# Entry into the tile loop of a routed block: fewer landings waited for, addresses ahead of the wait, first layer ahead of the second transpose, nine idle products

## What was changed

Five things change. Chunks 1 and 2 are dispatched without a wait for earlier landings; chunk 3 waits for chunks 0 to 2 as before; chunk 4 waits for chunk 3 as before, and once more in its middle for the landings of its first half. SyncE reads the addresses of the first four tiles as soon as the table is there, before it waits for the rows, and then issues the four fetches one behind the other. TensorE does the first layer of tile 0 ahead of the transpose of tile 1, and VectorE the relu of tile 0 ahead of the copy of tile 1. Nine 128x128 products of the identity with itself go into the PSUM bank of the transposes, behind the wait for the tables and ahead of the first transpose; nobody reads them.

```diff
+            def address(q):
+                return sp.value_load(tile_row[0:1, bass.ds(q, 1)], min_val=0, max_val=E * REGION - P)
+
+            def fetch(q, k):
+                at = address(q)
+                sp.wait_ge(xt_done, q - DEPTH + 1)
+                sp.wait_ge(dst_ready, q - DEPTH + 1)
                 sp.dma_start(xg[:, k, :], x_rows[bass.ds(at, P), :]).then_inc(x_in[k], 16)
 
-            for q in range(QE):
-                fetch(q, q % DEPTH, q // DEPTH, 0)
+            sp.wait_ge(tiles_ready, 1)
+            first_at = [address(q) for q in range(DEPTH)]
+            sp.wait_ge(dispatched[0], 16 * K2 * CHUNKS[NCH - 1][0])
+            for q, at in enumerate(first_at):
+                sp.dma_start(xg[:, q, :], x_rows[bass.ds(at, P), :]).then_inc(x_in[q], 16)
+            for q in range(DEPTH, QE):
+                fetch(q, q % DEPTH)
...
                 if c == 0:
                     pool.wait_ge(tags_ready, 1)
                     pool.wait_ge(pads_out, 16)
-                else:
-
+                if c == NCH - 2:
                     pool.wait_ge(dispatched[0], 16 * K2 * t0)
                 for t in range(t0, t0 + n):
+                    if c == NCH - 1 and t == t0:
+                        pool.wait_ge(dispatched[0], 16 * K2 * t0)
+                    if c == NCH - 1 and t == t0 + n // 2:
+                        pool.wait_ge(dispatched[1], 16 * K2 * (n // 2))
...
             copy_xt(0, 0)
-            copy_xt(1, 1)
             relu_low(0, 0, 0)
             relu_low(0, 0, 1)
+            copy_xt(1, 1)
...
             pe.wait_ge(by_q_ready, 2)
+            for _ in range(IDLE):
+                nc.tensor.matmul(ps_x[:, 0:P], ident, ident, start=True, stop=True)
             turn_x(0, 0, 0)
+            up(0, 0)
             turn_x(1, 1, 0)
-            up(0, 0)
```

More of the change, by code:

```diff
@@ L33 @@
 DIAG_FROM = 12
+IDLE = 9
 GROUPS = ((0, 4), (4, 4), (8, 4), (12, 2), (14, 2))
@@ L307, in _ @@
             sp.dma_start(b2_sb[:, :], b2[:, :]).then_inc(w_in, 16)
[L309 to L316, removed]
-                sp.dma_start(xg[:, k, :], x_rows[bass.ds(at, P), :]).then_inc(x_in[k], 16)
-            for q in range(QE):
-                fetch(q, q % DEPTH, q // DEPTH, 0)
+            def address(q):
[4 more added lines that the diff above has]
+                sp.wait_ge(dst_ready, q - DEPTH + 1)
+                sp.dma_start(xg[:, k, :], x_rows[bass.ds(at, P), :]).then_inc(x_in[k], 16)
+            sp.wait_ge(tiles_ready, 1)
[5 more added lines that the diff above has]
+                fetch(q, q % DEPTH)
             sp.wait_ge(tiles_ready, 2)
@@ L324, in _ @@
                 for k in range(DEPTH):
-                    fetch(DEPTH * i + k, k, i, 0)
+                    fetch(DEPTH * i + k, k)
             for q in range(DEPTH * (Q // DEPTH), Q):
-                fetch(q, q % DEPTH, Q // DEPTH, 0)
+                fetch(q, q % DEPTH)
             for k in range(DEPTH):
```

## The computation

```python
def attn(h):                       # h: (8, 256, 128), 8 heads of 16
    fl, fr = heads(h @ Wl.T), heads(h @ Wr.T)
    score = (leaky(fl) @ att_l)[..., :, None] + (leaky(fr) @ att_r)[..., None, :]
    ctx = softmax(score) @ fr
    return layernorm(h + merge(ctx) @ Wf.T) * gamma + beta

def ffn(t):
    probs = softmax(t @ Wr + br)
    topv, topi = top_k(probs, 2)
    gate = sum(one_hot(topi, 16) * topv[..., None], axis=-2)
    y = einsum('bseh,ehm->bsem', relu(einsum('bsd,edh->bseh', t, W1) + b1), W2) + b2
    return einsum('bse,bsem->bsm', gate, y)

x = layernorm(h + attn(h))
x = layernorm(x + ffn(x))
```

## Baseline

| | before |
|---|---|
| median of 3 executions | 197.83 us (197.09 to 199.14) |
| profiled execution | 196.8 us, span 195.0 us |
| busy: PE | 156.6 us (80%) |
| busy: DVE, ACT, POOL | 107.2, 103.0, 90.2 us |
| idle of POOL ahead of the dispatches (L529), mostly for landings of x_rows | 27.0 us |
| idle of PE ahead of the loop's transposes (L1098), for xg | 8.3 us |
| mean granted clock of TensorE | 0.855 |

### Profiler output for the unedited kernel

The page is one execution under the profiler, slowest core; times in us unless marked ns, Lnnn a source line. Parts: engine busy times, 40 slices in busy tenths (PEclk is TensorE's granted clock), DMA queues, the critical chain, the costliest instruction groups (busy, mean ns, idle before and its releaser), DMA issues.

```text
span 195.0 us, 4884 instructions
## 1 busy us (share of the span) xinstructions
PE 156.6 (80%) x1104; PEld 136.6 (70%) x1105; DVE 107.2 (55%) x548; ACT 103.0 (53%) x278; POOL 90.2 (46%) x100
## 2 busy tenths in 40 slices
PE   0979958995646640799999999999999999992960
PEld 0427447661535640799999999999999999952950
DVE  0224699767586530456656566666657565610381
ACT  2273585534820221256566778778787778520083
POOL 3069321608484774765454545545464545540000
PEclk9999995557655555589999999999999999999798
DMA  4799999991011111332222211221122121007614
GB/s 150 213 312 160 292 429 408 421 395 54 27 56 41 44 55 42 95 84 75 81 58 64 59 57 33 63 80 56 54 62 66 54 76 54 0 2 230 204 54 161
DMA packets 16301, 23.98 MB, mean 123 GB/s; under 512 B 2800, under 2 KB 11640, under 8 KB 15136
## 3 DMA queue, kind: packets, MB, share of 16 engines
q1 hardware_dynamic: 13472, 19.36, 31.7%
q0 software_dynamic: 2528, 4.24, 6.2%
q10 hardware_dynamic: 288, 0.23, 0.4%
HBM read 17.48 MB, written 7.32 MB: 127 GB/s over the span
## 4 chain that ended last, share of the span: by engine, by line
PE 54%; DMA 15%; POOL 12%; issue 6%; DVE 6%; ACT 3%; SPq 2%; POOLq 0%; DVEq 0%; ACTq 0%
PE bank L1110 23%; PE bank L1122 21%; POOL x_rows L529 10%; DMA x_rows<-x_rows,slot 7%; PE bank L1098 3%; DMA con<-consts 3%; PE bank L1153 2%; DMA ht_sb<-h_t 2%; DMA h_sb<-y_rows 2%; PE bank L1157 2%; ACT h_beta L479 1%; POOL leaky L506 1%; DMA xg<-x_rows 1%; DVE bst L613 1%; DMA y_rows<-yo,dst 1%
## 5 line engine op out<-in xcount | busy, mean ns | idle before, releaser
L540 POOL DMA_INDIRECT y_rows<-yo,dst x47 | 46.1, 982 | 42.7 <-DVE yo L806 41.0
L1110 PE MATMUL bank<-xt,w_now 128*128 128x128 f32 x376 | 52.0, 283 | 0.1
L1122 PE MATMUL bank<-w_sb,hid 128*128 x376 | 49.8, 276 | 0.0
L1110 PEld LDWEIGHTS bank<-xt,w_now 128*128 128x128 f32 x376 | 47.3, 198 | 0.7 <-issue 0.3
L1122 PEld LDWEIGHTS bank<-w_sb,hid 128*128 128x128 f32 x376 | 46.1, 194 | 0.0
L443 ACT ACTIVATE hid<-bank,by_q 128x128 f32<-128x128 f32 x94 | 29.4, 363 | 31.6 <-PE bank L1110 31.5
L529 POOL DMA_INDIRECT x_rows<-x_rows,slot x32 | 31.5, 985 | 27.0 <-DMA x_rows<-x_rows,slot 12.2
L806 DVE TENSOR_TENSOR yo<-bank,b_sb 128x128 f32<-128x128 f32 x47 | 13.7, 291 | 32.2 <-PE bank L1122 32.1
L796 DVE TENSOR_SCALAR hid<-bank,by_q 128x128 f32<-128x128 f32 x94 | 30.2, 346 | 2.1 <-PE bank L1110 1.4
L438 ACT ACTIVATE w_now<-w_sb 128x512 f32 x47 | 29.4, 627 | 1.9 <-issue 1.7
L1098 PE MATMUL bank<-par,xg 128*128 128x128 f32 x47 | 13.3, 284 | 8.3 <-DMA xg<-x_rows 8.3
(11 more groups left out here) (147 smaller groups left out, 203.3 us busy)
## 6 DMA issues: line engine op xcount, KB each, us to landing
w_sb<-w SPq DMA_DIRECT2D x8, 1024.0 KB, 16.4
xg<-x_rows SPq DMA_DIRECT2D x47, 65.0 KB, 1.8
x_rows<-pad_rows SPq DMA_DIRECT2D x1, 1040.0 KB, 10.3
ht_sb<-h_t SPq DMA_DIRECT2D x4, 256.0 KB, 4.0
h_sb<-h SPq DMA_DIRECT2D x4, 256.0 KB, 5.4
b_sb<-b SPq DMA_DIRECT2D x1, 1024.0 KB, 26.7
h_sb<-y_rows SPq DMA_DIRECT2D x4, 256.0 KB, 5.1
ht_sb<-y_rows SPq DMA_DIRECT2D x4, 256.0 KB, 5.7
```

The source lines that it names most:

```text
L540: nc.gpsimd.indirect_dma_start(y_rows[:, :], bass.IndirectOffsetOnAxis(ap=dst[:, q:q + 1], axis=0), yo[:, q % DEPTH, :], None, bounds_chec ...
L1110: ins = nc.tensor.matmul(ps_h[half][:, (c % 2) * P:(c % 2 + 1) * P], w1_now[:, k % 2, c * P:(c + 1) * P], xt[:, k % 2, :], start=True, sto ...
L1122: ins = nc.tensor.matmul(ps_y[k % 2][:, 0:D], hid[:, k % 2, c, :], w2_sb[:, bass.ds(e * F + c * P, P)], start=c == 0, stop=c == FC - 1)
```

## On the chip

Change in run time: -2.2%.

| | before | after |
|---|---|---|
| median of 10 executions each, side by side | 197.72 us (196.03 to 199.14) | 193.87 us (191.07 to 196.04) |
| ratio, with its 95% interval | | 0.978 (0.9732 to 0.9828) |
| profiled execution, span | 196.8 us, 195.0 us | 193.77 us, 191.9 us |
| idle of POOL ahead of the dispatches, what ended most of it | 27.0 us, landings 12.2 | 25.1 us, slots 11.1 |
| idle of PE ahead of the loop's transposes | 8.3 us, for xg | 0.5 us, for xt |

A forecast was written before the change was run, and what follows sets the result against it. It took GpSimd's dispatches, a fetch, then gapless TensorE to set the end. Tile 0's second layer ending at 79.6 instead of 84.6 us, with the loop unchanged, gave 5.0 us less: 193.0 us, range 191.3 to 195.2.

The forecast's parts named there:

- rows that land about 3.4 us sooner: GpSimd dispatches: chunk 2 starts at about 47.6 instead of 50.99 us, so first fetches' rows land near 71.3 instead of 74.66.
- the second fetch leave a few tenths after the rows were there: Fetches of tiles 0 and 1, no longer behind address reads: the second had left over 2 us after the rows.
- nine of them end 3.9 us behind the tables: TensorE ahead of tile 0's transpose: nine idle products at the half clock take 3.9 us, until about 75.3 us.
- a cost of 1.7 us of waiting: Tile 0 can be in SBUF at about 73.6 us but waits 1.7 us for the nine products, until about 75.3.
- the clock rise 4.3 us after they began: TensorE's clock rises some 4.3 us after gapless work begins; counted from 71.4 us, near 75.7.
- the forecast stretch of 8.3 us: Tables end at 71.33 us; tile 0's second layer ends at 79.6 instead of 84.6.
- The rival outcome: Gaps around tiles 0 and 1 keep the half clock some 10 us, tile 8 stalls: 199 us; slower by over 1%, 0.03.
- the added wait in the middle of the last chunk: Chunk 4 on GpSimd: 3 us of added wait ends it near 85 us, before tile 8 needs it near 89.

## Afterwards

### Why the prediction was right, and where its terms were off

**The main cause is that GpSimd no longer waits for landings between the first chunks.** The forecast said 193.0 us, 5.0 us less, and most of it from rows that land about 3.4 us sooner. (The kernel before stood at 197.83 us then, so that 5.0 less is 192.8.) The kernel took 193.87 us, 3.85 less, ratio 0.978 (0.9732 to 0.9828). With the new dispatch waits alone, and everything else as before, it took 193.42 us (ratio 0.9841, 0.9743 to 0.9939); with the old waits kept and the other four edits made it took 196.03 us (0.9951, 0.9911 to 0.999), and without the idle products too 197.0 (0.9992, 0.9948 to 1.0035). In the traces the stretch, the way from the end of the tables that TensorE waits for to the end of tile 0's second layer, shrank from 13.25 us to 9.88 by the waits alone, 3.37 of the 4.21 us that the whole change took off it (9.04). A few tenths of that are luck: in that execution the rows landed 0.42 us before the end of the tables, in the changed kernel 0.17 behind it. With the rows placed alike it is near 2.8 of 4.2, an estimate from the two traces. The mechanism was as forecast: chunk 2's slots lay ready for 3.6 us behind landings that nobody needed; after the change its first dispatch follows them by 0.3 us. Counted from the first dispatch of all, ahead of every edit, the rows that tile 0 needs landed 38.2 us later instead of 41.3: 3.1 us sooner, against the 3.4 forecast.

The Trainium skill, DMA: Bandwidth & Descriptors, section on the anatomy of a DMA of the SWDGE (gpsimd) path, puts most of the about 2 us of fixed cost down to the receipt of the last write. The traces agree on the size where the DMA engines had little to do: the rows that tile 0 needs landed 2.3 to 2.6 us behind the start of the last dispatch. What part of that is the receipt no run here shows. The first of the two waits that the change took out went far beyond that size. In the kernel before, chunk 0's rows landed 5.65 us behind the start of their last dispatch, while the DMA engines were busy all the time (share 1.02, 419 GB/s from 37 to 43 us):

```profile
37.37 5.65 DMA x_rows<-x_rows,slot
```

That wait left GpSimd idle for 5.47 us, the one ahead of chunk 2 for 2.20. Of the 7.7 us only 3.1 reached the rows, mostly because GpSimd then waited for chunk 2's slots instead (3.62 us).

**The early addresses and the new order.** SyncE reads the first addresses ahead of its wait for the rows, and tile 0's first layer goes ahead of tile 1's transpose. The forecast had the second fetch leave a few tenths after the rows were there, instead of 2 us. It does. Their worth was not given by itself. Counted from the landing of the rows to the end of tile 0's second layer, the traces put it at 0.94 us with the old waits (9.92 to 8.98) and at 0.64 with the new ones (10.30 to 9.66), one trace each. The times alone do not resolve it.

**The idle products raised the clock later than forecast and gave little.** The forecast let nine of them end 3.9 us behind the tables, at a cost of 1.7 us of waiting, and the clock rise 4.3 us after they began. They lasted 4.18 us, held tile 0 for 1.9 us (it could be there at 75.0, its transpose began at 76.92), and the clock rose 5.2 us after they began, when the first layer of tile 0 had been running for 0.3 us. The mis-sized terms of the sum are these: 0.3 us in the products' length, 0.1 in their start, and 0.4 between their end and the end of tile 0's second layer (4.7 us against 4.3). Together they are the difference between the forecast stretch of 8.3 us and the measured one of 9.04. The forecast also did not ask what the same kernel does without the products. It does as well within the scatter: 193.98 us, stretch 9.20. From the landing of the rows it is 9.66 us without products and 8.9 with nine, but the clock was late in that one trace without them: it rose 7.3 us after tile 0's transpose began, where two other traces with the new order show 5.7 and 5.8. So the products gave back by the clock at least what they took by the wait, and what is left over is between nothing and some 0.8 us in the traces, and 1.0 us by the medians with the old waits (196.03 against 197.0); no run fixes it. Five products, which held nothing back, took 192.75 us (ratio 0.9729, 0.9686 to 0.9773), the lowest of all medians, with a stretch of 9.41 and a clock that rose no sooner; why they are not slower than nine stays open.

**What the trace after lost ahead of the tables is not the change.** In the profiled executions the tables ended at 71.3 us before and at 72.8 after. The first slots, ahead of every edit, were already 1.44 us late (34.53 against 33.09), behind a granted clock of 0.66 against 1.00 from 20 to 25 us, which is the likely cause. In eight traces, of seven kernels that do the same up to there, the tables ended anywhere from 69.2 to 72.8. Of the 1.15 us that the medians fall short of the forecast, about 0.8 is in the terms above; the rest is within the scatter. That the time came out within 0.9 us of the forecast is in part luck: the sum leaned on an early clock bought with nine products, and the kernel without them takes the same time within the scatter.

**The rival outcome.** The way to a slower kernel was a clock that stays at the half for 10 us of the loop, with a stall at tile 8. Neither came: the clock was full from 78.1 us to the end of the loop, and the transposes of the loop waited 0.5 us in all, for a copy of VectorE's and never for a fetch, in spite of the added wait in the middle of the last chunk. That wait was put at 3 us and left GpSimd idle for 1.58.

### What to carry to other kernels

A wait for completion between batches of writes that do not depend on each other costs a landing each time (5.5 and 2.2 us of idle time here), and it also hides how early the next batch was ready: compare the end of its operand with the start of its issue, and drop the wait where they differ. Expect less than the idle time back, as the next thing waited for, here the slots, takes over. Idle products ahead of a stage cost a wait that is certain and give back a clock that is not: nine raised it and held the stage for 1.9 us, five held nothing and the clock rose no sooner, and behind nine a wait of 3.66 us let it fall again; so measure the kernel without them before keeping them. When several parts are changed at once, run the largest alone and the rest without it: here one edit out of five carried two thirds to four fifths of what the traces show. And before a few tenths between two traces are read as an effect, look at where their common starting points lie.

### What the runs showed of the hardware that was not expected

**The clock fell again in a wait of 3.66 us.** In the kernel with nine products and the old waits the granted clock was 1.00 at 75.0 to 75.5 us and 0.50 from 76.0 to 76.5, with TensorE idle from 73.3 to 76.95. The work behind the wait then ran at the half clock until 82.8 us. It is the pattern that the Trainium skill, TensorE: Matmul & The Clock Gate, describes under HAM oscillation, a wait for data that sends TensorE back to the low clock.

**The clock ahead of the tables differs between executions, and after the change it decides more of the time.** Two windows, of the kernel before and of the kernel with the new dispatch waits alone (the granted clock is the number behind the five busy times), in a part where both give TensorE the same work to do:

```profile
40.00:44.00 4.00, 4.00 (x12) 2.71 (x11) 3.28 (x25) 0.56 (x3) 0.19 (x1) 0.50 0.92 379
```

```profile
40.00:44.00 4.00, 2.57 (x12) 1.07 (x11) 3.79 (x32) 1.42 (x5) 2.98 (x4) 1.00 1.00 410
```

In the second, 1.2 GHz had given way to 2.4, and chunk 2's slots were ready at 44.8 us instead of 47.35. The kernel with the old waits and nine products had the fast clock there too (1.00 in the same window), its tables ended at 69.5 us, and yet its rows came at 74.80, as late as before (74.66): behind the first dispatch, the waits for landings had made the rows independent of TensorE's pace. In the three traces with the old waits the rows landed 41.1 to 41.9 us after the first dispatch began. With the waits gone they follow the slots, and a lucky execution passes its luck on: 37.7 to 38.6 us in the four traces with the slow clock in that window, and 35.4 in the one with the fast clock, the run with the new waits alone, whose rows landed at 68.80 us. The ten executions of the changed kernel spread over 5.0 us (191.07 to 196.04), the ten of the kernel before beside them over 3.1; without the three longest of the one and the longest of the other it is 2.9 and 2.3. Whether the coupling widens the spread of the times is therefore open. The Trainium skill, TensorE: Matmul & The Clock Gate, says in the part on the warm-up mystery that the number of slow products is "run-variable". The traces agree: over executions of the changed kernel the mean granted clock ran from 0.847 to 0.878, and in the kernels with the new order that came to tile 0 with a slow clock and no products just ahead, it rose 5.7, 5.8 and 7.3 us after the transpose began.

**The slowest landing fell where the DMA engines were busiest.** A dispatch of 128 rows landed 5.65 us behind its start where the share of the DMA engines was 1.02, and 2.48 us behind it one chunk later (44 to 50 us, share 0.16), both in the kernel before. With the old waits and no idle products it was 5.70 us in the same place. That the load is the cause is argued and was not tested.
